# Projections as three fp16 products of split halves, on eight cores

**Trace summary.** One profiled execution on the slowest core, in us unless ns is written; L12 is line 12 of the kernel. 1 busy time (PEld: TensorE's weight loads), 2 busy tenths in 40 slices (PEclk: granted clock), 3 DMA queues, 4 the chain that ended last, 5 costly groups with the idle time before them and its releaser, 6 DMA issues. The chain is left out here.

```text
span 841.2 us, 25667 instructions; the slowest of 8 cores (826.2 to 841.2 us)
## 1 busy us (share of the span) xinstructions
PE 740.9 (88%) x10139; PEld 643.7 (77%) x10186; DVE 605.2 (72%) x2093; ACT 506.9 (60%) x1211; POOL 496.2 (59%) x628
## 2 busy tenths in 40 slices
PE   0688989989899899898998989989999998998984
PEld 0466856868788688787896889779888988988874
DVE  5786364363477575674775788649999999999962
ACT  3465356285573764746737654158888777787730
POOL 4329253613634636456355313329999999999970
PEclk9999879699999999999999999999999999999998
DMA  6780300000001001001000030160000000100102
GB/s 171 135 234 4 63 2 14 2 2 14 2 2 34 2 3 32 3 8 27 2 21 2 3 82 14 39 185 2 13 11 8 13 10 8 16 8 9 15 11 55
DMA packets 44140, 26.91 MB, mean 32 GB/s; under 512 B 31252, under 2 KB 40740, under 8 KB 43428
## 3 DMA queue, kind: packets, MB, share of 16 engines
q1 hardware_dynamic: 40608, 24.27, 12.6%
q10 hardware_dynamic: 3412, 1.00, 0.7%
HBM read 18.44 MB, written 3.93 MB: 27 GB/s over the span
## 5 line engine op out<-in xcount | busy, mean ns | idle before, releaser
L2192 DVE SCALAR_TENSOR_TENSOR cm_B<-cm_ring,s_V,cm_B 128x256 f32<-128x256 f32 x304 | 144.3, 475 | 2.0 <-DVE cm_B L2192 0.5
L877 DVE CUSTOM_DVE_ANT_0 st_Sm<-st_psS,k_mask 128x196 f32<-128x196 f32 x256 | 77.0, 356 | 84.7 <-PE st_psS L539 79.1
L2192 DVE SCALAR_TENSOR_TENSOR cm_A<-cm_ring,s_V,cm_A 128x256 f32<-128x256 f32 x288 | 136.6, 474 | 0.2 <-PE cm_ring L2001 0.2
L637 PE MATMUL st_psF<-k_w2T,st_h 128*128 128x128 f32 x896 | 117.3, 277 | 10.2 <-ACT st_h L779 4.5
L756 ACT COPY st_PT<-st_psT 98x512 f32<-98x512 f32 x128 | 74.7, 584 | 71.2 <-PE st_psT L556 71.1
L637 PEld LDWEIGHTS st_psF<-k_w2T,st_h 128*128 128x128 f32 x896 | 112.9, 192 | 2.9 <-DVE st_late L952 0.9
L2266 POOL TENSOR_TENSOR cm_PA<-cm_PA,cm_ZA 128x512 f32<-128x512 f32 x80 | 102.0, 1275 | 11.6 <-ACT cm_ZB L2120 11.6
L2001 PE MATMUL cm_ring<-s_mhl,cm_X1hi 128*128 128x128 f16 x1024 | 93.0, 219 | 6.7 <-DVE cm_B L2192 6.6
L748 ACT ACTIVATE st_Pr<-st_Sm,st_nmax 128x196 f32<-128x196 f32 x256 | 96.3, 449 | 2.7 <-DVE st_nmax L877 2.7
L2001 PE MATMUL cm_ring<-s_mhl,cm_X0hi 128*128 128x128 f16 x1024 | 92.7, 219 | 5.1 <-DVE cm_B L2192 4.8
L556 PE MATMUL st_psT<-k_ident,st_Pr 128*98 128x128 f32 x512 | 81.9, 284 | 14.7 <-ACT st_PT L756 10.5
(11 more groups left out here) (375 smaller groups left out, 1591.6 us busy)
## 6 DMA issues: line engine op xcount, KB each, us to landing
pr_x<-in_x_dram SPq DMA_DIRECT2D x4, 512.0 KB, 9.4
st_strip<-in_x_dram SPq DMA_DIRECT2D x8, 256.0 KB, 3.2
st_h<-in_L_ffn_M_phi_plus_dram SPq DMA_DIRECT2D x16, 128.0 KB, 3.7
st_h<-n_L_ffn_M_phi_minus_dram SPq DMA_DIRECT2D x16, 128.0 KB, 3.8
s_f<-table_f SPq DMA_DIRECT2D x1, 2048.0 KB, 10.8
s_f2g<-table_f SPq DMA_DIRECT2D x1, 2048.0 KB, 13.7
s_yt<-cm_Yi SPq DMA_DIRECT2D x31, 64.0 KB
u_dram<-st_uhl SPq DMA_DIRECT2D x40, 32.0 KB
```

The lines of the kernel that those rows point to most:

```text
L637: mm = pe.matmul(bank[:, r * P:(r + 1) * P], h[:, f, r * P:(r + 1) * P], tok["w2T"][:, f, :], start=(f == 0 and r == 0), stop=(f == FT - 1 ...
L877: ins = v.tensor_tensor_reduce(Sm[s][:, j, :], psS[j][:, 0:KEYS], pers["mask"][:], -1.0, 3.0e38, ALU.add, ALU.min, nmax[s][:, j:j + 1])
L2192: v.scalar_tensor_tensor(out=sums(s), in0=term(z, i), scalar=value, in1=so_far, op0=ALU.mult, op1=ALU.add).then_inc(d_summed, 1)
```

**Old kernel.**

| | before |
|---|---|
| median of 2 runs | 841.25 us (835.85 to 846.64) |
| profiled execution, its own time | 842.91 us |
| span of its slowest core (core 2) | 841.2 us |
| spans of its eight cores | 826.2 to 841.2 us |
| busy: PE, PE weight load, DVE, ACT, POOL | 88%, 77%, 72%, 60%, 59% |
| 240 to 300 us (inside the strips): PE, DVE, ACT, POOL busy of 60 us | 55.69, 40.41, 38.42, 30.23 |
| 60 to 120 and 120 to 180 us: PE busy of 60 us, granted clock | 54.14, 0.85 and 54.51, 0.87 |
| first strips block starts | at about 28.5 us |

**Computes.**

```python
def _L0_conv_ref(x, Wq, Wk, Wv, rel_h, rel_w):      # x: [B, 128, 64, 64]
    q = jnp.einsum('bchw,oc->bohw', x, Wq)
    xp = jnp.pad(x, ((0, 0), (0, 0), (PAD, PAD), (PAD, PAD)))
    k = jnp.einsum('bchw,oc->bohw', xp, Wk)
    v = jnp.einsum('bchw,oc->bohw', xp, Wv)
    kp = _unfold(k, K, H, W)                        # K = 7, PAD = 3
    vp = _unfold(v, K, H, W)
    kh, kw = jnp.split(kp, 2, axis=1)
    kp = jnp.concatenate([kh + rel_h, kw + rel_w], axis=1)
    kp = kp.reshape(B, g, O // g, H, W, K * K)      # g = 8 heads
    vp = vp.reshape(B, g, O // g, H, W, K * K)
    qg = q.reshape(B, g, O // g, H, W, 1)
    attn = jax.nn.softmax((qg * kp).sum(axis=2), axis=-1)
    return jnp.einsum('bghwn,bgchwn->bgchw', attn, vp).reshape(B, O, H, W)

x = x + _L0_conv_ref(_gn(x), L0_conv_Wq, L0_conv_Wk, L0_conv_Wv, L0_conv_rel_h, L0_conv_rel_w)
t = _to_tokens(x)
t = t + _L1_attn_ref(_ln_t(t), ...)
t = t + _L1_ffn_ref(_ln_t(t), ...)
```

**Patch.** The float32 projections become float16 ones. The normalized image is kept as two float16 halves (a rounded one and the rest), scaled by 64; the weights too, scaled by 16384 over their largest magnitude, which is found on the chip and undone by the scale of the copies out of PSUM. Each product is now three (high by high, low by high, high by low), accumulated in PSUM. The value products read 128 columns of the windows where they read 98. Only the first 11 rows of the image are normalized in `prepare`; the other 53 rows are in the strips block, by ScalarE twice (once into the high half, once in place) and by GpSimd once (the low half), and the buffer of the image is shared with the filter table `f1`, whose load now waits for that.

```diff
+        wmax, up, down, code, mtop, mdiag, ones = (sb("pr_" + n, [P, k]) for n, k in
+                                                   (("wmax", 2), ("up", 2), ("down", 2), ("code", 2), ("mtop", 1), ("mdiag", 2), ("ones", P)))
...
+        def halves_of(part):
+
+            spread = [pers["wk"][:, part, n, :].rearrange("p (j i) -> p j i", i=32)[:, :, 0:HC] for n in range(2)]
+            return [(psT[0][:, 0:P], wq_half[:, part, :], 0), (psG[:, 0:HEADS * WIN], g_half[:, part, :], 1)] + \
+                   [(psT[1][:, 64 * n:64 * n + 64].rearrange("p (j i) -> p j i", i=HC), spread[n], 0) for n in range(2)] + \
+                   [(psT[2][:, 0:P], pers["wv"][:, part, :], 0)]
...
-            pe.wait_ge(w_in_s[0], 16)
-            pe.transpose(psT[0][:, 0:P], w_in[:, 0, :], pers["ident"][:]).then_inc(weights_t, 1)
+            pe.wait_ge(w_in_s, 48)
+            for n in range(3):
+                pe.transpose(psT[n][:, 0:P], w_in[:, n, :], pers["ident"][:]).then_inc(weights_t, 1)
             pe.wait_ge(relbd_ready, 1)
             pe.matmul(psG[:, 0:HEADS * WIN], w_in[:, 0, :], relbd[:].rearrange("p g k -> p (g k)"),
                       start=True, stop=True).then_inc(g_done, 1)
-            for n in (1, 2):
-                pe.wait_ge(w_in_s[n], 16)
-                pe.transpose(psT[n][:, 0:P], w_in[:, n, :], pers["ident"][:]).then_inc(weights_t, 1)
-
-            pe.wait_ge(mean_ready, 1)
+            pe.wait_ge(max_found, 2)
+            pe.transpose(psM[0:2, 0:P], wmax[:], pers["ident"][:]).then_inc(max_moved, 1)
+            pe.wait_ge(max_found, 3)
+            pe.matmul(psM[:, P:P + 2], ones[0:2, :], mdiag[0:2, :], start=True, stop=True).then_inc(max_moved, 1)
...
-            act.wait_ge(weights_t, 1)
+            act.wait_ge(weights_t, 3)
             act.wait_ge(pch, LAYOUTS)
+            act.wait_ge(max_found, 4)
+            for src, to, n in halves_of(0):
+                act.activation(to, src, ACT.Copy, scale=up[:, n:n + 1]).then_inc(high_ready, 1)
+            act.wait_ge(w_low, 2)
             for s in range(2):
-                src = psT[0][:, s * 64:s * 64 + 64].rearrange("p (j i) -> p j i", i=HC)
+                src = wq_half[:, :, s * 64:s * 64 + 64].rearrange("p l (j i) -> p l j i", i=HC)
                 for y in range((PQ, 16)[s]):
-                    act.copy(pers[("LA", "LB")[s]][:, y, :].rearrange("p (j i) -> p j i", i=32)[:, :, 0:HC], src)
-            act.wait_ge(g_done, 1)
-            G = psG[:, 0:HEADS * WIN].rearrange("p (g k) -> p g k", k=WIN)
+                    act.copy(pers[("LA", "LB")[s]][:, :, y, :].rearrange("p l (j i) -> p l j i", i=32)[:, :, :, 0:HC], src)
+            G = g_half[:].rearrange("p l (g k) -> p l g k", k=WIN)
             for y in range(PQ):
-                act.copy(pers["LA"][:, y, :].rearrange("p (j i) -> p j i", i=32)[:, :, HC + y:HC + y + WIN], G[:, 0:4, :])
+                act.copy(pers["LA"][:, :, y, :].rearrange("p l (j i) -> p l j i", i=32)[:, :, :, HC + y:HC + y + WIN], G[:, :, 0:4, :])
             for c in range(16):
-                dst = pers["LB"][:, c, :].rearrange("p (j i) -> p j i", i=32)
+                dst = pers["LB"][:, :, c, :].rearrange("p l (j i) -> p l j i", i=32)
                 n = min(WIN, 16 - c)
-                ins = act.copy(dst[:, :, HC + c:HC + c + n], G[:, 4:8, 0:n])
+                ins = act.copy(dst[:, :, :, HC + c:HC + c + n], G[:, :, 4:8, 0:n])
                 if n < WIN:
-                    ins = act.copy(dst[:, :, HC:HC + WIN - n], G[:, 4:8, n:WIN])
+                    ins = act.copy(dst[:, :, :, HC:HC + WIN - n], G[:, :, 4:8, n:WIN])
             ins.then_inc(by_act, 1)
-            act.wait_ge(weights_t, 2)
-            for s in range(2):
-                act.copy(pers["wk"][:, s, :].rearrange("p (j i) -> p j i", i=32)[:, :, 0:HC],
-                         psT[1][:, s * 64:s * 64 + 64].rearrange("p (j i) -> p j i", i=HC))
-            act.wait_ge(weights_t, 3)
-            act.copy(pers["wv"][:], psT[2][:, 0:P]).then_inc(by_act, 1)
             act.wait_ge(scale_ready, 1)
-            act.activation(xpad[:, PAD + XSPLIT:PAD + HH, PAD:PAD + WW],
-                           xs[:, 0, :].rearrange("p (h w) -> p h w", w=WW)[:, XSPLIT:], ACT.Identity,
-                           scale=rs[:, 0:1], bias=nb[:, 0:1]).then_inc(by_act, 1)
-            act.wait_ge(by_act, 3)
+            act.activation(xpad[:, 0, PAD:PAD + XFIRST, PAD:PAD + WW],
+                           xs[:, 0, :].rearrange("p (h w) -> p h w", w=WW)[:, 0:XFIRST], ACT.Identity,
+                           scale=rs, bias=nb).then_inc(high_ready, 1)
+            act.wait_ge(by_act, 1)
+            act.wait_ge(high_ready, 6)
...
+            v.wait_ge(w_in_s, 48)
+            v.tensor_reduce(wmax[:, 0:1], w_in[:].rearrange("p n c -> p (n c)"), AX.X, ALU.max, apply_absolute_value=True)\
+                .then_inc(max_found, 1)
...
+            v.wait_ge(max_moved, 1)
+            ch.link(v.tensor_reduce(mtop[0:2, :], psM[0:2, 0:P], AX.X, ALU.max))
+            ch.link(v.tensor_scalar(mtop[0:2, :], mtop[0:2, :], TINY, None, ALU.max))
+            v.tensor_scalar(mdiag[0:2, :], pers["ident"][0:2, 0:2], mtop[0:2, 0:1], None, ALU.mult).then_inc(max_found, 1)
             stats(0)
+            v.wait_ge(max_moved, 2)
+            ch.then(v.tensor_scalar(down[:], psM[:, P:P + 2], 1.0 / (W_SCALE * XN_SCALE), None, ALU.mult))
+            ch.link(v.reciprocal(up[:], psM[:, P:P + 2]))
+            v.tensor_scalar(up[:], up[:], W_SCALE, None, ALU.mult).then_inc(max_found, 1)
+            v.wait_ge(max_found, 4)
+            scl = pers["scl"]
+            ch.then(v.tensor_tensor(code[:, 1:2], down[:, 1:2], down[:, 0:1], ALU.subtract))
+            ch.then(v.tensor_scalar(scl[:, 1:2], down[:, 0:1], -1.0, 1.0, ALU.mult, ALU.add))
+            ch.link(v.tensor_copy(scl[:, 2:3], down[:, 0:1]))
+            ch.then(v.scalar_tensor_tensor(out=scl[:, 0:1], in0=code[:, 1:2], scalar=code[:, 0:1], in1=down[:, 0:1],
+                                           op0=ALU.mult, op1=ALU.add))
+            ch.then(v.scalar_tensor_tensor(out=scl[:, 1:2], in0=scl[:, 1:2], scalar=code[:, 0:1], in1=down[:, 0:1],
+                                           op0=ALU.mult, op1=ALU.add))
+            for k, ((src, to, n), (_, high, _)) in enumerate(zip(halves_of(1), halves_of(0))):
+                v.wait_ge(high_ready, 4 if k == 2 else k + 1)
+                v.scalar_tensor_tensor(out=to, in0=src, scalar=up[:, n:n + 1], in1=high, op0=ALU.mult, op1=ALU.subtract)\
+                    .then_inc(w_low, 1)
...
-            ch.then(v.tensor_scalar(xpad[:, PAD:PAD + XSPLIT, PAD:PAD + WW],
-                                    xs[:, 0, :].rearrange("p (h w) -> p h w", w=WW)[:, 0:XSPLIT],
-                                    gm[:, 0:1], rs[:, 0:1], ALU.subtract, ALU.mult))
+            ch.link(v.tensor_scalar(xf[:], xs[:, 0, :].rearrange("p (h w) -> p h w", w=WW)[:, 0:XFIRST],
+                                    gm[:, 0:1], rs, ALU.subtract, ALU.mult))
+            v.wait_ge(high_ready, 6)
+            ch.then(v.tensor_tensor(xpad[:, 1, PAD:PAD + XFIRST, PAD:PAD + WW], xf[:],
+                                    xpad[:, 0, PAD:PAD + XFIRST, PAD:PAD + WW], ALU.subtract))
...
+        xwin_all = sb("st_xwin", [P, 2 * 2 * NPAIR * KEYS + P - HALF + 2], F16)
+        xwin = xwin_all[:, 0:2 * 2 * NPAIR * KEYS].rearrange("p (l n k) -> p l n k", l=2, k=KEYS)
...
+            if i:
+                pe.wait_ge(S["x_rest"], 1)
+                pe.wait_ge(S["x_low"], 1)
+            flat = pers["xpad"][:].rearrange("p l h w -> p l (h w)")[:, :, KCOLS * ROWS * i:KCOLS * ROWS * i + NX]
             for s in range(2):
                 hot = pers["hot" + "AB"[s]][:].rearrange("p h w -> p (h w)")
                 for n in range(2):
                     cols = slice(first + n * half, first + (n + 1) * half)
-                    pe.matmul(psS[2 * s + n][:, 0:half], pers["wk"][:, s, :], flat[:, cols], start=True, stop=False)
+                    for m, (hw, hx) in enumerate(THREE):
+                        pe.matmul(psS[2 * s + n][:, 0:half], pers["wk"][:, hw, s, :], flat[:, hx, cols], start=(m == 0), stop=False)
                     mm = pe.matmul(psS[2 * s + n][:, 0:half], pers["identb"][:], hot[:, cols], start=False, stop=True)
...
-                mm = pe.matmul(qb[:, m], pers["LB"][:, m, :], xn3[:, PAD:PAD + ROWS, PAD + m:PAD + m + 49:16],
-                               start=True, stop=True)
+                for k, (hw, hx) in enumerate(THREE):
+                    mm = pe.matmul(qb[:, m], pers["LB"][:, hw, m, :], xn3[:, hx, PAD:PAD + ROWS, PAD + m:PAD + m + 49:16],
+                                   start=(k == 0), stop=(k == 2))
...
-                mm = pe.matmul(psT[:, 64 * y_:64 * y_ + 64], pers["LA"][:, y_, :],
-                               xn3[:, PAD + y_, PAD:PAD + WW], start=True, stop=True)
+                for k, (hw, hx) in enumerate(THREE):
```

(75 more changed lines are left out.)

51 lines of the change are left out of this document (26 added, 25 removed).

**Outcome.** The kernel now needs 2.7% more time.

The change made the kernel slower: 861.26 us (median of 11 runs, 859.84 to 865.01) against 843.53 us of the kernel before beside it. Ratio 1.0268, with a 95% interval from 1.0225 to 1.0311. The ratio, here and in the experiments, leaves out disturbed executions (of the kernel before, up to 905.87 us) and the medians do not, so it is not the quotient of the two medians. The cores' spans went from 826.2 to 841.2 us up to 848.5 to 857.4 us, and the mean granted clock of TensorE from 0.976 to 0.991 down to 0.958 to 0.969.

What follows compares the result with a forecast made beforehand. The prediction took TensorE to set the pace in the middle strips. From 841 us it took 23 us for eight strips' cheaper projections and added 10 us for the start, giving 828 us, range 817 to 841.

Steps and rivals of the forecast that it cites:

- The price of the products: Strip projections: three float16 products at 0.17 us replace one float32 product; 2.4 us saved a strip, about 0.5 more in keys.
- Eight strips give 23 us, nearly all of it on the chain: Strips: TensorE, busy 55.69 of 60 us, sets the pace, so the projections' savings over eight strips shorten the kernel by 23 us.
- The clock: First strips, in the 845 us counter-case: TensorE, with less work, is held at its lower clock for longer than before.
- The start: Before and in strips 0 and 1: strips start 5 us later, queries 3 us, window copies and late filter table about 2.

**Why the prediction was wrong.**

It forecast 828 us, 13 us faster; 861 us was measured against 843.5, so the time ended on the other side and above the range.

The main cause: in the steady strips the changed kernel is bound by a chain of VectorE and GpSimd beside TensorE (mean, root, arguments, cosine, product, and behind it the maxima that TensorE's next scores need). The change shortened TensorE's projections by 2.9 us, from the first key product to the next strip's first scores, and lengthened that chain by 0.8 us, while it had only 0.8 to 0.9 us to spare (the last of the maxima lay ready for 0.8 us before TensorE used it; after the change it was late by 3.7 us and TensorE stood for 2.8). TensorE then stops for some 2.8 us in each strip and runs some 3 us at half its clock. With the cosine made 2.8 us shorter and nothing else changed, the kernel took 834.68 us and not 861.26, and a strip 52.8 us and not 57.3; in the kernel before, the same shorter cosine changed nothing (ratio 0.9989, 0.9941 to 1.0036).

Point by point:

- **The price of the products** was right in sum, and in part by luck. Three float16 products of 0.17 us in all for one float32 product of 0.220 to 0.237 us, and half a microsecond from the keys, were to save 2.9 us in a strip. With the other chain out of the way a strip went from 55.7 to 52.8 us, 2.9 us less. Two of the terms missed and cancelled: the 16 products with `LB` were to save 1.1 us and saved 0.5 (one float32 product came every 0.208 us and not 0.237, which was read from the lengths of the weight loads), and the 8 with `LA` were to save 0.5 us and saved 1.0 (a triple took 0.103 us and not 0.17). Values (0.8 expected, 0.9 measured) and keys (0.5 and 0.55) were right.
- **"Eight strips give 23 us, nearly all of it on the chain"** is the step that failed. The prediction took a TensorE that is busy 55.69 of 60 us, with little idle time in front of its projections, as the one that sets the pace with any amount to spare behind it. It didn't ask what runs beside the projections and when that is needed. The timeline before showed it: VectorE already waited 1.32 us for the cosine, right ahead of maxima that lay ready for only 0.8 us when TensorE used them. From strip 1 to the last attention step the kernel became 10.3 us longer, where some 17 us less were counted on (six strips' projections); with the shorter cosine it became 16.9 us shorter. A fourth, superfluous product in each group made it 7 us faster (854.49 us), which no reading with TensorE's work as the limit allows.
- **The clock** was named only as a risk of the first strips. It fell in the later ones, and because of the stop: with products that nobody reads put in the 2.8 us, the strips took 55.8 us and not 57.3, and the kernel 853.02 us. So about 1.5 us a strip is the half clock. At the full clock a strip takes what it took before the change (55.7 us): of the 0.8 to 0.9 us to spare the longer chain used 0.8, and nothing was left to gain.
- **The start** was to cost 10 us in strips 0 and 1. The first scores came 15.6 us later and 7.8 us of that was left at strip 1, so the sum was of the right size. Its parts were not. The strips block was to start 5 us later and started 10 us later (26.2 to 36.3 us, median of the cores). The search for the largest magnitude gives 1.7 us of that and nothing at the end when left out (860.57 us). What the prediction had missed was GpSimd's 6.41 us subtraction: on every core one VectorE instruction took 6.0 to 7.0 us beside it (on core 5 one on 16 x 16 numbers took 5.99 us, and 0.22 us without it), and on that core TensorE waited 3.5 us for it. Leaving the subtraction out brought the first scores forward by 6.2 us and the end by 2.3 us, which is not clear of noise (857.85 us). The lightest start tried had constants for the search, no subtraction and the image's statistics ahead of the weights; it brought the first scores forward by 9.3 us and the end by 3.3 us (medians 861.26 to 856.39 us).
- **The tail** behind the strips, which the change does not touch and the prediction put at nothing, took 3.3 us more. It took longer on four of the eight cores only (364.8 to 369.5 us where the others have 361.1 to 362.4), those on which TensorE stood still for 1.8 to 4.6 us at about 565 us and the clock fell behind it.
- **Not settled:** what stops TensorE there, and the part of the start (3.4 us of 7.8 at strip 1) that stays with the lightest start tried. That the 0.8 us of the second chain come from GpSimd's doubled window copies is read from the trace (the root waits while GpSimd copies); no run took the copies away.

The sum of the trace: 7.8 us by strip 1, 10.3 us in the strips, 3.3 us behind them, 21.4 us in all. With the shorter cosine, so nearly without the chain's wait, the change gains at most a little: 831.5 to 823.2 us in the spans, where the old kernel with the same shorter cosine takes 827.8, and 0.4% in the timed ratio, whose interval (0.9910 to 1.0007) reaches no difference.

**What to carry to other kernels.**

Before a shorter stage is priced, find the chains that run beside it on other engines and the place where both meet again; the gain ends at the slack of the second chain, and a full TensorE does not show that slack. Idle time in front of the engine that would be next to bind (VectorE's 1.32 us here) shows that this engine already waits for something else, and how long its result lies ready before it is used (0.8 us here) is the bound. A stop of TensorE cost more than its length here, 1.5 us more for 2.8, as the clock fell behind it, so a saving that turns into idle time can end as a loss. Cheap tests tell such a case: make the suspected chain shorter, and make the "limiting" engine's work longer.

**What the runs showed of the hardware that was not expected.**

- GpSimd can hold VectorE up, and at times for more than one of its instructions. With constants in place of the search for the largest magnitude, a two-input VectorE operation on 128 x 144 numbers took 4.97 us beside 15 GpSimd copies of 0.3 us each, where the same kind of operation on as many numbers took 0.31 us at 38.31 us in the same trace; and six small copies took 6.95 us beside one GpSimd subtraction of 6.44 us. It is not always so: beside the same 15 copies the operation took 0.91 us on core 5 of the changed kernel, and about 5 us on only one of its eight cores; in the kernel before, beside 7 such copies of 2.1 us in all, it took some 2.63 us on six of eight. What decides between the two is not known. The Trainium skill, page "SBUF — State Buffer", section "Who interferes with whom", says that VectorE and GpSimd share one pair of ports under an exclusive lock that is held for the whole instruction; the 5.99 us beside the 6.41 us agree with it. The wait across 15 copies is longer than one instruction's.
- Right behind 2.83 us without a product, and in the middle of a stage that kept TensorE busy for over 90% of the time, the clock was granted at 0.50 (356 to 358 us); it was back at 1.00 from 360 us on. In the spectral part it was 0.50 from 566 to 568 us on core 6, where TensorE had stood still for 1.81 us up to 565.02 us.
- A ScalarE copy of 128 x 512 float32 numbers out of PSUM took 585 ns as a plain copy and 687 ns with a scale for each partition. GpSimd's clearing of `LB` took 1.80 us for 2048 float32 numbers and 3.59 us for 4096 float16 numbers, the same bytes, and 2048 float16 numbers (`LA`) 1.80 us: it goes by numbers.
